# A transformer's first attention: whole-sample scores, their minimum, and the exponential by head

## What was changed

Scores of a whole sample (16 heads) now fill four PSUM banks, from four groups of 32 rows instead of two of 64; keys are masked by the parity of their head instead of by a quarter. Q is scaled by -1/4 when it is copied out, so that the bank holds -S/4. VectorE takes the minimum of this instead of the maximum, and no longer writes a difference. ScalarE makes the exponential from PSUM, one instruction per head and sample (69x69), with scale -1 and the minimum as its bias. The transposed weights take part of banks 4 and 5, the weighed values another part of the same banks. Each engine's order in a pair is written out anew; Q, K of the pair after the next are made in a pair.

```diff
-        sc = k.ps[:, 0:2, :]
-        tb = k.ps[:, 2:4, :]
-        vb = k.ps[:, 4:6, :]
+        sc = k.ps[:, 0:4, 0:2 * W2T]
+        tb = k.ps[0:NT, 4:6, 0:CW]
+        vb = k.ps[:, 4:6, CW:CW + W2T]
...
+        NEG = -HD ** -0.5
...
+            def scores(i, q, j):
+                pe.wait_ge(s_kd, i * 2 + (q + 1))
+                n = unit(i, q, 2 * j)
                 if not (isinstance(n, int) and n == 0):
-                    pe.wait_ge(s_sub, n)
-                for c in range(2):
-                    rows = slice(64 * c, 64 * c + 64)
-                    x = pe.matmul(sc[0:NT, c, 0:CW], qT[q][rows, h, NT * j:NT * j + NT],
-                                  kd[q][rows, j, h, :], start=True, stop=True)
+                    pe.wait_ge(s_exp, n)
+                t = NT * j
+                for m in range(2):
+                    for r in range(4):
+                        rows = slice(32 * r, 32 * r + 32)
+                        x = pe.matmul(sc[0:NT, r, W2T * m:W2T * m + W2T].rearrange("p (e t) -> p e t", e=2),
+                                      qT[q][rows, m, t:t + NT], kd[q][rows, m, :, t:t + NT], start=True, stop=True)
                 x.then_inc(s_S, 1)
 
-            def turn(i, q, u):
-                n = unit(i, q, u)
+            def turn(i, q, j, m):
+                n = unit(i, q, 2 * j + m)
                 pe.wait_ge(s_nrm, n + 1)
-                if not (isinstance(n, int) and n == 0):
+                if m == 1:
                     pe.wait_ge(s_te, n)
+                elif not (isinstance(n, int) and n == 0):
+                    pe.wait_ge(s_xa, sample(i, q, j))
                 for h in range(8):
-                    x = pe.transpose(tb[0:NT, h // 4, NT * (h % 4):NT * (h % 4) + NT],
-                                     eb[u][:, NT * h:NT * h + NT], k.ident[0:NT, 0:NT])
+                    x = pe.transpose(tb[:, h // 4, NT * (h % 4):NT * (h % 4) + NT],
+                                     eb[2 * j + m][:, NT * h:NT * h + NT], k.ident[0:NT, 0:NT])
                 x.then_inc(s_T, 1)
 
...
+            def weigh(i, q, j):
+                pe.wait_ge(s_te, unit(i, q, 2 * j + 2))
+                for m in range(2):
+                    for c in range(2):
+                        for r in range(4):
+                            x = pe.matmul(vb[HP * r:HP * r + HP, m, NT * c:NT * c + NT],
+                                          k.vp[q][:, j, 8 * c + 4 * m + r, :],
+                                          ets[m][:, CW * c + NT * r:CW * c + NT * r + NT], start=True, stop=True)
                 x.then_inc(s_PV, 1)
 
...
+            def pair(i, q, prev, nxt, two_on):
                 ni, nq = after(i, q)
                 bi, bq = before(i, q)
...
+                turn(i, q, 0, 0)
+                if prev:
+                    project(bi, bq, use(i, q, PROJ))
+                drained(pe, FIRST[V, 0] if isinstance(i, int) and (i, q) == (0, 0) else use(bi, bq, V))
+                turn(i, q, 0, 1)
+                if nxt:
+                    values(nq, use(i, q, V))
+                weigh(i, q, 0)
+                if nxt:
+                    scores(ni, nq, 0)
+                if prev:
+                    back(bq, use(i, q, PROJ), use(i, q, BACK))
+                turn(i, q, 1, 0)
+                if two_on:
+                    turn_tokens(i + 1, q, use(i, q, HT))
+                turn(i, q, 1, 1)
+                if two_on:
+                    drained(pe, use(i, q, HT))
+                    heads_of(q, Q, use(i, q, Q))
+                weigh(i, q, 1)
+                if nxt:
+                    drained(pe, FIRST[Q, 1] if isinstance(i, int) and (i, q) == (0, 0) else use(bi, bq, Q))
+                    scores(ni, nq, 1)
+                if two_on:
+                    heads_of(q, K, use(i, q, K))
 
...
+            def exps(i, q, j):
+                for a in range(2):
+                    u = 2 * j + a
+                    act.wait_ge(s_mx, unit(i, q, u) + 1)
+                    for c in range(2):
+                        for h in range(4):
+                            g, o = h // 2, 2 * c + h % 2
+                            x = act.activation(eb[u][:, NT * (4 * c + h):NT * (4 * c + h) + NT],
+                                               sc[0:NT, 2 * a + g, NT * o:NT * o + NT], ACT.Exp, scale=-1.0,
+                                               bias=mx[u][:, 4 * g + o:4 * g + o + 1])
+                    x.then_inc(s_exp, 1)
+
+            def turned(i, q, j, m):
+                act.wait_ge(s_T, unit(i, q, 2 * j + m) + 1)
+                copy(ets[m][:].rearrange("p (c t) -> p c t", c=2), tb).then_inc(s_te, 1)
+
+            def out_heads(i, q, j):
+                act.wait_ge(s_PV, sample(i, q, j) + 1)
+                copy(oT[q][:, :, NT * j:NT * j + NT].rearrange("p (c m) t -> p m c t", m=2),
+                     vb.rearrange("p m (c t) -> p m c t", c=2)).then_inc(s_xa, 1)
+
+            def pair(i, q, prev, nxt, two_on):
                 ni, nq = after(i, q)
                 bi, bq = before(i, q)
...
+                turned(i, q, 0, 0)
+                turned(i, q, 0, 1)
+                exps(i, q, 1)
+                if prev:
+                    with_bias(pT[bq], use(i, q, PROJ))
+                out_heads(i, q, 0)
+                turned(i, q, 1, 0)
+                if two_on:
+                    to_sb(hT[q], use(i, q, HT))
+                turned(i, q, 1, 1)
+                if nxt:
+                    exps(ni, nq, 0)
+                out_heads(i, q, 1)
+                if two_on:
+                    to_sb(qT[q], use(i, q, Q), NEG)
+                    to_sb(kT[q], use(i, q, K))
+
...
+            def least(i, q, j):
+                dve.wait_ge(s_S, sample(i, q, j) + 1)
+                for a in range(2):
+                    dve.tensor_reduce(mx[2 * j + a][:].rearrange("p (r h) -> p r h", r=2),
+                                      sc[0:NT, 2 * a:2 * a + 2, :].rearrange("p r (h t) -> p r h t", h=4),
+                                      X, ALU.min).then_inc(s_mx, 1)
+
+            def sums(i, q, j):
+                for m in range(2):
+                    u = 2 * j + m
+                    n = unit(i, q, u)
+                    dve.wait_ge(s_exp, n + 1)
+                    dve.tensor_reduce(sm[u][:], eb[u][:].rearrange("p (h t) -> p h t", h=8), X,
+                                      ALU.add).then_inc(s_sum, 1)
+                    dve.wait_ge(s_sum, n + 1)
+                    dve.reciprocal(rc[u][:], sm[u][:]).then_inc(s_rc, 1)
 
...
+            def pair(i, q, prev, nxt, two_on):
                 ni, nq = after(i, q)
                 bi, bq = before(i, q)
...
+                least(i, q, 1)
+                if two_on:
+                    ln_stats(i + 1, q)
+                sums(i, q, 1)
+                if nxt:
+                    v_pad(nq, use(i, q, V))
+                if two_on:
+                    ln_apply(i + 1, q)
+                if prev:
+                    add_proj(bi, bq, use(i, q, BACK))
+                if nxt:
+                    least(ni, nq, 0)
+                    sums(ni, nq, 0)
+
+            dve.tensor_reduce(par[:], k.mask[:].rearrange("p (h e) -> p e h", e=2), X, ALU.add).then_inc(s_par, 1)
...
+            def norm(i, q, j):
+                for m in range(2):
+                    u = 2 * j + m
+                    pool.wait_ge(s_rc, unit(i, q, u) + 1)
+                    e = eb[u][:].rearrange("p (h t) -> p h t", h=8)
+                    pool.tensor_tensor(e, e, rc[u][:].unsqueeze(2).broadcast_to([NT, 8, NT]),
+                                       ALU.mult).then_inc(s_nrm, 1)
+
+            def by_parity(q, u):
                 drained(pool, u)
...
+                pool.tensor_tensor(kd[q][:], kT[q][:].unsqueeze(2).broadcast_to([128, 2, 2, W2T]),
+                                   par[:].unsqueeze(1).unsqueeze(3).broadcast_to([128, 2, 2, W2T]),
+                                   ALU.mult).then_inc(s_kd, 1)
+
+            def pair(i, q, prev, nxt, two_on):
+                if two_on:
+                    ln_rstd(i + 1, q)
+                norm(i, q, 1)
+                if nxt:
+                    norm(*after(i, q), 0)
+                if two_on:
+                    by_parity(q, use(i, q, K))
 
```

More of the change, by code:

```diff
@@ L349, in attention @@
         four = lambda n, s, d=F32: [sb(f"{n}{i}", s, d) for i in range(4)]
-        H = k.H
         st = two("at_st", [NT, 2, 6])
@@ L357, in attention @@
         kT = two("at_kT", [128, 2, W2T])
-        kd = two("at_kd", [128, 2, 2, CW])
-        half = sb("at_half_mask", [128, 4])
-        s_half = sem("s_at_half_mask")
+        kd = two("at_kd", [128, 2, 2, W2T])
+        par = sb("at_parity", [128, 2])
         eb = four("at_e", [NT, HALF])
@@ L367, in attention @@
         pT = two("at_pT", [128, 2, W2T])
+        s_par = sem("s_at_parity")
         s_st, s_mv, s_ve, s_rs, s_hn = (sem(f"s_at_{n}") for n in ("stats", "meanvar", "vareps", "rstd", "hn"))
@@ L371, in attention @@
```

(202 more changed lines are left out.)

## The program it belongs to

```python
# h: 32 samples x 69 tokens x 256; 16 heads of 16
y = layernorm(h)
q, k, v = split(y @ w_qkv)                     # each 16 heads x 16
attn = softmax(q @ k.T * 16 ** -0.5, axis=-1)  # 69 x 69 for each head and sample
o = (attn @ v)                                 # heads put side by side again
h = h + o @ w_proj + b_proj
```

## The kernel as it stood

| | |
|---|---|
| median of 3 runs | 1230.56 us (1229.58 to 1233.13) |
| profiled execution, its time | 1231.47 us |
| profiled execution, its span | 1229.7 us |
| mean granted TensorE clock | 0.864 of full |
| TensorE matmul busy | 947.8 us (77%) |
| VectorE busy | 681.9 us (55%) |
| ScalarE busy | 454.0 us (37%) |
| GpSimd busy | 439.2 us (36%) |

### Its profile

How to read it: one execution, slowest core, us unless ns; L and a number is a source line. 1 busy time by engine, 2 the same in 40 slices (tenths; PEclk the granted TensorE clock), 3 DMA queues, 4 the chain that set the end, 5 groups by cost and what they waited for, 6 DMA issues and landing times. The chain is left out here.

```text
span 1229.7 us, 21072 instructions
## 1 busy us (share of the span) xinstructions
PE 947.8 (77%) x7528; PEld 771.0 (63%) x7528; DVE 681.9 (55%) x1560; ACT 454.0 (37%) x879; POOL 439.2 (36%) x443
## 2 busy tenths in 40 slices
PE   0793289999995532999936999999999999917766
PEld 0452266676674521788825999889898999803333
DVE  3309478888885540122113556666666665537865
ACT  0223144454443252111103435454454544317621
POOL 2008435555453454800024243453434532110033
PEclk9976689999997555999975999999999999967666
DMA  9300000000001513554200000000000000000011
GB/s 189 99 1 0 1 1 2 0 0 0 0 1 57 171 29 89 175 174 167 99 20 10 1 11 1 9 7 3 7 0 7 3 2 1 1 0 1 0 28 46
DMA packets 33075, 43.53 MB, mean 35 GB/s; under 512 B 8944, under 2 KB 27394, under 8 KB 33028
## 3 DMA queue, kind: packets, MB, share of 16 engines
q1 hardware_dynamic: 23536, 33.67, 9.3%
q0 software_dynamic: 8256, 8.34, 2.6%
q10 hardware_dynamic: 1236, 0.91, 0.3%
HBM read 34.21 MB, written 9.04 MB: 35 GB/s over the span
## 5 line engine op out<-in xcount | busy, mean ns | idle before, releaser
L1568 DVE TENSOR_TENSOR ta_o_lo<-ps,ta_o_hi 128x552 fp32r<-128x552 f32 x128 | 93.7, 732 | 140.5 <-ACT ta_o_hi L1430 140.5
L1430 ACT ACTIVATE ta_o_hi<-ps 128x552 fp32r<-128x552 f32 x128 | 81.4, 636 | 213.6 <-PE ps L1359 213.6
L1376 PE MATMUL ps<-ta_o_hi,tied_w_hi 128*128 128x276 f32 x512 | 155.8, 304 | 0.4 <-DVE ta_o_lo L1568 0.4
L1377 PE MATMUL ps<-ta_o_lo,tied_w_hi 128*128 128x276 f32 x512 | 149.1, 291 | 0.0
L1378 PE MATMUL ps<-ta_o_hi,tied_w_lo 128*128 128x276 f32 x512 | 149.1, 291 | 0.0
L1694 POOL TENSOR_TENSOR ta_e<-ta_e,ta_rc 69x552 f32<-69x552 f32 x64 | 70.9, 1109 | 157.7 <-DVE ta_rc L1556 157.5
L708 POOL TENSOR_TENSOR at_e<-at_e,at_rc 69x552 f32<-69x552 f32 x64 | 70.7, 1105 | 89.4 <-DVE at_rc L658 89.4
L1376 PEld LDWEIGHTS ps<-ta_o_hi,tied_w_hi 128*128 128x128 f32 x512 | 97.6, 191 | 6.6 <-issue 6.1
L1377 PEld LDWEIGHTS ps<-ta_o_lo,tied_w_hi 128*128 128x128 f32 x512 | 97.6, 191 | 0.0
L1378 PEld LDWEIGHTS ps<-ta_o_hi,tied_w_lo 128*128 128x128 f32 x512 | 97.4, 190 | 0.0
L1357 PE MATMUL ps<-ta_at_hi,ta_xhi 69*128 69x276 f32 x256 | 78.6, 307 | 6.7 <-DVE ta_at_lo L1561 3.7
(11 more groups left out here) (248 smaller groups left out, 2245.1 us busy)
## 6 DMA issues: line engine op xcount, KB each, us to landing
w<-in_L_ffn_W SPq DMA_DIRECT2D x16, 1024.0 KB, 8.0
ex_tied_w<-in_L_attn_weight POOLq DMA_DIRECT2D x4, 1024.0 KB, 9.4
img_hi<-in_x SPq DMA_DIRECT2D x4, 576.0 KB, 11.3
expert_rows<-zero SPq DMA_DIRECT2D x4, 552.0 KB
ex_x<-expert_rows SPq DMA_DIRECT2D x8, 276.0 KB
expert_outputs<-ex_y SPq DMA_DIRECT2D x8, 276.0 KB
img_lo<-in_x SPq DMA_DIRECT2D x2, 576.0 KB, 17.9
out<-H SPq DMA_DIRECT2D x8, 144.0 KB
```

The lines of the kernel that those rows point to most:

```text
L1376: pe.matmul(o, w_hi, o_hi, start=(g == 0 and t == 0), stop=False)
L1377: pe.matmul(o, w_hi, o_lo, start=False, stop=False)
L1430: return act.activation(dst, src, ACT.Copy)
L1568: dve.tensor_tensor(r(ol), vb[:, :, 0:CW].rearrange("p j (h t) -> p j h t", h=4), r(oh), ALU.subtract).then_inc(s_ol, 1)
```

## Timing with the edit

Slower: a run takes 7.0% more time than it did.

| | before | after |
|---|---|---|
| median | 1230.49 us (4 runs, 1229.58 to 1233.13) | 1316.49 us (4 runs, 1314.58 to 1318.93) |
| ratio | | 1.0696, interval 1.0669 to 1.0724 |
| span of the profiled execution | 1229.7 us | 1312.8 us |
| mean granted TensorE clock | 0.864 | 0.803 |
| ScalarE busy | 454.0 us | 519.8 us |

The change costs 86 us; 45 were forecast. First, where it lies: the first row sums of the attention start at 150.5 us before and 151.7 after, and the layer norm of the routing that follows starts at 392.1 us before and at 478.4 after. All of the loss is in this stage, which the text ahead placed some 15 us too late.

What follows compares the result with a forecast made beforehand. TensorE was taken to bound the old kernel at 14.2 us a pair; a loop of waits, 17.4 less 0.4, makes 17.0 after, so 2.8 us for each of 16 pairs adds 45 us: 1275 us, range 1238 to 1308.

Steps and rivals of the forecast that it cites:

- TensorE bound the old kernel, and the direction: Attention stage: TensorE busy 28.56 of 30 us at full clock, a pair every 14.2 us; slower given 0.83.
- 12.8 had been given: ScalarE's work per pair after the change: about 12.8 us, so it still fits.
- The price of one exponential, 0.24 us back to back: ScalarE's 16 small exponentials per sample: 0.24 us each, 3.8 us a sample in place of 1.3.
- The loop at full clock, 17.0 us: Chain of waits through one pair of samples: terms sum to 17.4 us, less about 0.4 for overlapping tails.
- wait of 0.5 us for the minimum: Loop term ahead of the next sample's exponentials: 0.5 us, since VectorE does the minimum last.
- 2.0, 1.35 and 0.5: Loop terms between both exponential stretches: row sum, reciprocal and normalization 2.0; transposes and copy 1.35; minimum wait 0.5 us.
- 6.0 had been summed: Loop terms after the second exponentials: scores, K and transposes 2.5; projection 2.15; transposes and copy 1.35 us.
- its clock may lose a little: TensorE idles in the loop, so its clock may lose a little; no size given.
- The multiplier: Loss per pair times number of pairs: 2.8 us for each of 16 pairs, 45 us.
- The projection between two transposes of a sample: TensorE's projection, now between two transposes, counted as 2.15 us of the loop.
- The way in which it would have ended faster: Exponentials at 0.14 us shrink the loop by 3.2 us, TensorE binds again, near 1215 us; faster given 0.12.
- The 1.4 us on the scores: TensorE's score matmuls, 2.8 us a pair, may fall by about 1.4 with four row groups side by side.

## Afterwards

### Why the prediction was wrong

The main cause of the loss is a loop of waits that the small exponentials and the new order make together, and the half clock that TensorE falls to behind the loop's gaps. With the gaps filled by extra matmuls, 46 of the 86 us were gone; the other 40 are the longer loop at full clock. Each part alone is cheap: the exponentials by head in the old order took 1247.6 us, the new order with wide exponentials and no bias 1215.9, both together 1316.5, against 1230.5 before. Whether the number of the exponentials or their bias counts for more was not tested.

**TensorE bound the old kernel, and the direction: right.** It was busy 28.56 of 30 us at full clock, at 14.3 us a pair (14.2 was forecast from the count of records). The new kernel is slower, as forecast, with ScalarE far from full (16.62 of 30 us). It is busy 11.1 us a pair; 12.8 had been given, where the forecast's own terms add up to about 12.0.

**The price of one exponential, 0.24 us back to back: nearly right.** It is 0.21 (3.38 us for 16), so the two stretches in a pair are 6.8 us, not 7.6. From its own start to its own end one takes 343 ns in the mean. The Trainium skill, "ScalarE: Activation LUTs", section "What ACT_TABLE_LOAD costs", has 280 ns and 0.833 ns for each element where the bias is a pointer. By that 69 elements are an estimated 337 ns, and the trace agrees with its 343.

**The loop at full clock, 17.0 us: right as a whole, by terms that offset.** With TensorE kept at full clock by extra matmuls the loop was 17.3 us. The exponentials were 0.8 us shorter than summed, and there was no wait of 0.5 us for the minimum, which was ready before ScalarE got to it. But between the first exponentials' end and the second ones' start lay 4.9 us (283.08 to 287.99), where 2.0, 1.35 and 0.5, or 3.9, had been summed. The normalization of 1.1 us was not on the path there. The row sum and the reciprocal were, and behind them on VectorE the copy of the values to SBUF (0.67 us), which the transposes of the projection's output wait for, then two rounds of transposes and copies on one pair of PSUM banks. From the end of the second stretch of exponentials to the start of the next pair's first one lay 5.6 us (291.39 to 297.00), where 6.0 had been summed. That the whole came out within 0.3 us is in part luck.

**The step that failed: "its clock may lose a little", which had no term in the sum.** TensorE's clock fell to 1.2 GHz for about 13.5 of 20.5 us, behind an idle time of 1.65 us. At that level eight transposes took 1.14 us instead of 0.66, and the K matmuls 2.2 instead of 1.2, and these lie on the loop. It grew from 17.3 to 20.5 us, 3.2 us a pair; filling the gaps gave back 46 us (1316.5 to 1270.5). That is more than the 41 us by which the forecast of 1275 missed. The forecast treated idle TensorE time as free: once the engine is not what binds, its work was taken at the durations of the old trace, which were all at full clock. The Trainium skill, "TensorE: Matmul & The Clock Gate", section "HAM oscillation — how this bites in real kernels", describes such a pattern with waits for DMA: each wait drops the clock, so that every round starts slow. The windows of this kernel agree, at 0.50 behind the wait for the exponentials and 1.00 in the run with the gaps filled; its longest wait, 1.65 us, is shorter than those of the page's example.

**Which idle time lowers the clock is not shown.** With the projection moved the clock fell in every second pair behind idle times of only 0.63 and 0.49 us. With the wide exponentials it stayed at 1.00 in pairs that had an idle time of 0.79 us.

**The multiplier: a little too large.** 16 pairs were counted, but (20.5 - 14.3) x 16 = 99 us, and the loss is 86. From the first projection to the fourteenth, 13 full rounds, the traces have 265.3 us against 186.0, which is 79.3 more. The start of the stage and its last two pairs, which prepare no later pair's tokens, Q and K, add only about 6 us together.

**The projection between two transposes of a sample, named as a term of 2.15 us: on the path, as forecast.** In the trace of the new kernel the transposes, the projection and the next transposes follow each other without a gap (313.26, 314.19, 316.27). Moving it, with nothing else changed, to where TensorE waits for exponentials took the time to 1291.5 us, 25 us less. Much of that is clock, since pairs of 17.3 us at a mean clock of 0.90 take turns with pairs of 20.3 at 0.66; at full clock the move is worth an estimated 1.5 us a pair.

**The way in which it would have ended faster: near, and in part by luck.** With exponentials of 0.14 us each the loop was to shrink by 3.2 us, TensorE to bind again with 1.4 us less work, and the time to be 1215. No run has exponentials at that price. With wide ones and no bias (1.13 us for what takes 16 small ones) a pair takes 13.1 us, TensorE is busy 11.9 of them, and the time is 1215.9 us. But the forecast's own terms give 13.8 us for the loop and 12.8 for TensorE, so about 1224 and 1208 us, and 1215 lies between. The 1.4 us on the scores were right: 16 records took 0.71 us at full clock, 1.4 us a pair instead of 2.8.

### What to carry to other kernels

When a change makes another engine's stretch longer, lay out one round of the loop from wait to wait, not the busy sums: here ScalarE was busy 56% of this stage at most (16.89 of 30 us) and still set the pace. Then look where TensorE will stand idle in that round, and price its work on the path behind each gap at half clock as well; that price was more than half of this loss. The split of one instruction into eight is hidden or exposed by the order around it: 17 us in the old order, and 101 in the new one, where the bias came with the split (1316.5 against 1215.9).

### What was not expected of the hardware

- Adding work made the kernel faster: 24 small matmuls a pair kept the granted clock at 1.00 and took 46 us off.
- Exponentials of 69x69 from PSUM with a bias overlap well: 343 ns in the mean for one, 3.38 us for 16, so each after the first added 0.20 us.
- Once lowered, the clock stayed at 0.50 while TensorE was busy 10.74 of 12.07 us (302.12 to 314.19, the sums of the four windows). It came back near 314.5, when the engine had been busy without a gap since 310.12.
- With the projection moved the same round did not settle at one length: pairs of 17.3 and 20.3 us took turns, with mean clocks of 0.90 and 0.66.
